# Counting spikes by thresholds: a macaron transformer block with a five-level spike count

## The chip, the cores and the metric

The kernel runs on one core of a Trainium2 chip. The metric is device time in microseconds for one call of the kernel. TensorE is called PE here, VectorE is DVE, ScalarE is ACT, GpSimd is POOL, and SP is the engine that issues the DMAs, as the profile calls them.

## The reference

The input is x, sixteen sequences of 512 positions with 128 channels, in float32. Three residual blocks follow each other, and each begins with a layer norm:

```
x = x + 0.5 * ffn(layernorm(x), W_fc, W_proj)
x = x + attention(layernorm(x), w_qkv, w_out, b_out)      # 16 heads of 64, causal, ALiBi slopes
x = x + 0.5 * ffn(layernorm(x), W_fc, W_proj)

ffn:  h = square(relu(x @ W_fc.T));  y = h @ W_proj.T     # 128 -> 512 -> 128
      mem = 0; count = 0
      repeat 5 times:
          reset = (mem - 1 > 0)
          mem   = 0.9 * mem + y - reset
          count = count + (mem - 1 > 0)
      return count / 5
```

The recurrence sees one number y per element and returns a count from 0 to 5, so each output element is a function of its own y alone.

## The kernel before

The loop runs over 16 batches b, and in each over 8 slots (one pair of heads each) of 6 beats. A place in the program is written (slot, beat). In a beat PE computes a tile of scores (lines 440, 441), DVE adds the bias and takes the maximum (747), ACT takes the exponential (1090), DVE the reciprocal of the row sum (756), and POOL multiplies by it (1274). PE then transposes the probabilities (454) and multiplies them by the values (468).

The two feed-forward blocks and the projections are woven into this as side work. Tables written by hand say in which beat each piece stands: SIDE for PE and ACT, and SPIKE1 and SPIKE3 for the steps of the spike recurrence on DVE. The feed-forward of the next batch and that of the batch before run inside the attention of the current batch. Each engine's instructions run in program order, and semaphores tie the engines together.

Three layer norms end in four tensor_scalar instructions each, which write xn (line 780). PE transposes xn (496), ACT and DVE split it into a high and a low part, and all products of the projections are made of three matmuls from such parts (420, 421, 424).

Ahead of the loop a head does the first feed-forward of batch 0, and behind it a tail does the last one of batch 15. Nothing else is left to overlap there, so both work in two halves of 256 columns, with line 802 and following on DVE:

- PE makes the hidden layer, ACT applies the ReLU (1194 first half, 1198 second half), and the square follows: first half on DVE (967), second half on POOL (1287).
- PE multiplies by W_proj (612), ACT copies the result to ysb (1190).
- DVE runs 13 spike steps per half, those of the second half woven into those of the first with a lead of 7, and adds the count to x (824).

In the head the second layer norm follows (988, 994, 1328, 1330, 1001), then the first projections from `twice_view`, a doubled copy of the first weights (product3, 420 to 424), their high parts on ACT (1237, 1239) and low parts on DVE (1023, 1025). The weights are split on the way: ACT multiplies the query weights by a constant per head (1216, 16 instructions) and makes the high parts (1219 to 1223), DVE makes the low parts of queries and keys (980, in a first piece of 128 columns and a rest of 896), POOL those of values and output (1333, 1335). The function keep_warm (561) issues matmuls whose result nobody reads.

One full-width spike step before:

```
mem, sign, fires = (ysb, 1.0, ALU.is_gt) if n < 3 else (negmem, -1.0, ALU.is_lt)
```

It picks the operand for step n. The steps then go in turn through a comparison added to the count (804), decay and input (807), and the reset (810).

Of the kernel before, what the change touches and what calls it, by code (L numbers as in the profile page):

```python
# [1 line left out]

# [3 lines left out]
ALU = mybir.AluOpType  # L6
# [16 lines left out]
MASKED = 3.0e38  # L23

# [76 lines left out]
SPIKE1 = [(2, 4), (3, 2), (3, 4), (3, 4), (4, 0), (4, 1), (4, 2), (4, 4), (4, 5), (5, 0), (5, 4), (5, 4), (6, 0), (6, 1)]  # L101
SPIKE3 = [(6, 4), (6, 4), (7, 0), (7, 1), (7, 1), (7, 2), (7, 3), (7, 3), (7, 5), (8, 4), (9, 0), (9, 1), (9, 2), (9, 4)]
# [7 lines left out]
def macaron_kernel(nc: bass.Bass, x, w_qkv, w_out, b_out, w_fc, w_proj, out):  # L110
    ctx = ExitStack()
    with ctx:
# [48 lines left out]
        negmem = sb("negmem", [P, N])  # L161
        drive = sb("drive", [P, N])
# [20 lines left out]
        def weights_twice(kind, low, h):  # L183
# [5 lines left out]
        fc_raw, proj_raw = probT[:, 0, :], probT[:, 1, :]  # L189

# [7 lines left out]
        s_wfc_hi, s_wfc_lo, s_wproj_out, s_whi, s_wlo = (  # L198
            sem(n) for n in ("s_wfc_hi", "s_wfc_lo", "s_wproj_out", "s_whi", "s_wlo"))
# [15 lines left out]
        s_scaled, s_wrest = sem("s_scaled"), sem("s_wrest")  # L215
# [201 lines left out]
        def _(pe):  # L417
# [167 lines left out]
            def block_by_halves(w, b, made):  # L585
# [21 lines left out]
                def y_half(half):  # L607
                    for i in range(FC):
                        pe.wait_ge(*((first["hid"], e * FC + i + 1) if half == 0 else (s_hid[w], b * FC + i + 1)))
# [19 lines left out]
            def head():  # L629
# [11 lines left out]
                keep_warm(9, score_bank[1])  # L641
                for half in range(2):
# [4 lines left out]
                    keep_warm(3, score_bank[1])  # L647
                pe.wait_ge(s_xhi[2], 1)
                for m, (h, kind) in enumerate(FIRST):
                    if m < 2:  # L650
                        pe.wait_ge(s_wtwice, m + 3)
                    weights = [twice_view[:, c:c + P] for c in (weights_twice(kind, low, h) for low in range(2))]
                    product3(first_bank[m][:, :], *weights, xa_hi[:, 0, :], xa_lo[:, 0, :],
                             (s_xlo[2], 1) if m == 0 else None).then_inc(s_dup, 1)
# [81 lines left out]
        def _(dve):  # L736
# [47 lines left out]
            spike_ops = 3 * (STEPS - 1) + 1  # L784

            def spike_step(w, b, n, half=None):
# [8 lines left out]
                if n < 2:  # L795
                    dve.wait_ge(s_ysb[w], b * 2 + (1 if half == 0 else 2))
                else:

                    dve.wait_ge(made, base + (n if n % 3 != 1 else n - 1))
                mem, sign, fires = (ysb, 1.0, ALU.is_gt) if n < 3 else (negmem, -1.0, ALU.is_lt)  # L800
                if n == 0:
# [17 lines left out]
            def block_by_halves(dst, src, w, b, done, between={}):  # L819
# [10 lines left out]
                for n in range(spike_ops + lead):  # L830
                    if n < spike_ops:
                        spike_step(w, b, n, 0)
                    if n >= lead:
                        spike_step(w, b, n - lead, 1)
# [540 lines left out]
```

## Time and profile before

| what | value |
|---|---|
| median of 3 runs | 1604.28 us (1604.19 to 1605.71) |
| the profiled execution's own time | 1604.18 us |
| its span, from first to last instruction | 1602.1 us |
| granted TensorE clock, mean | 0.996 |
| PE busy | 1553.9 us (97%) |
| DVE busy | 1291.9 us (81%) |
| ACT busy | 1307.0 us (82%) |
| POOL busy | 961.2 us (60%) |

The profiled execution took 2.1 us more than its span: that part lies before the first and after the last instruction. It is 0.1 us below the median of the runs. Busy shares are means over the whole span; the head and the tail, at either end, have their own limits.

### The profile page before, as it was taken

To read this page: it belongs to the slowest core of one execution; us is meant where nothing else is said; L and a number is where in the kernel's file an instruction comes from. 1 tells how busy PE (TensorE), PEld (TensorE's weight loads), DVE (VectorE), ACT (ScalarE), POOL (GpSimd) and SP (SyncE) were. 2 spreads that over 40 slices of the span, in tenths; PEclk is the share of its full clock that TensorE was granted. 3 is DMA by queue.
4 is the path that set the end of the run, shared out by engine and by line. 5 is a ranking of instruction groups with operands and counts; after the bars stand their busy time and mean duration, and the time that the engine had idled before them with its cause. 6 is when DMAs were issued, how large, how long until landed. Compare 5 with 4: busy or idle time off the path is not lost.

```text
span 1602.1 us, 34004 instructions
## 1 busy us (share of the span) xinstructions
PE 1553.9 (97%) x10365; PEld 1249.5 (78%) x10365; DVE 1291.9 (81%) x4353; ACT 1307.0 (82%) x3496; POOL 961.2 (60%) x1263
## 2 busy tenths in 40 slices
PE   6899999999999999999999999999999999999996
PEld 5777877788787878778788787878778788787785
DVE  7686797878879788797878879788797878978757
ACT  4788888888888888888888888888888888888883
POOL 4656656666566566656666566666656566556562
PEclk9999999999999999999999999999999999999999
DMA  2544544444545444544444545444544445544540
GB/s 88 112 101 101 110 106 106 106 96 105 111 97 117 105 90 103 119 97 106 106 100 103 117 98 109 103 100 103 114 102 103 101 102 109 107 101 93 122 90 14
DMA packets 80051, 163.10 MB, mean 102 GB/s; under 512 B 12800, under 2 KB 30848, under 8 KB 79744
## 3 DMA queue, kind: packets, MB, share of 16 engines
q1 hardware_dynamic: 79872, 160.94, 46.6%
q8 instruction: 85, 1.39, 0.4%
q14 instruction: 94, 0.77, 0.1%
HBM read 6.88 MB, written 4.19 MB: 7 GB/s over the span
## 4 chain that ended last, share of the span: by engine, by line
PE 87%; DVE 8%; issue 2%; POOL 1%; ACT 1%; DMA 0%; DVEq 0%; SPq 0%; ACTq 0%; POOLq 0%
PE bank L454 16%; PE bank L468 14%; PE bank L440 11%; PE bank L441 10%; PE bank L420 7%; PE bank L424 7%; PE bank L421 7%; PE bank L513 7%; DVE xn L780 3%; PE bank L523 2%; PE bank L526 2%; PE bank L524 2%; PE bank L496 2%; DVE negsc L747 1%; POOL rstd L1294 1%
## 5 line engine op out<-in xcount | busy, mean ns | idle before, releaser
L1274 POOL TENSOR_TENSOR prob<-prob,rsum 128x512 f32<-128x512 f32 (+3 forms) x1024 | 769.9, 767 | 485.7 <-DVE rsum L756 483.0
L1090 ACT ACTIVATE prob<-negsc,negmax 128x512 f32<-128x512 f32 (+3 forms) x1024 | 574.3, 563 | 165.1 <-DVE negmax L747 162.7
L747 DVE CUSTOM_DVE_ANT_0 negsc<-bank,dist 128x512 f32<-128x512 f32 (+3 forms) x1024 | 467.1, 475 | 0.0
L1101 ACT COPY probT<-bank 128x512 f32<-128x512 f32 x635 | 349.0, 584 | 22.4 <-PE bank L454 16.5
L440 PE MATMUL bank<-keys,queries 128*128 128x256 f32 (+2 forms) x1024 | 348.0, 351 | 0.5 <-DVE keys L1025 0.3
L454 PE MATMUL bank<-ident,prob 128*128 128x128 f32 x2540 | 347.5, 272 | 0.5 <-POOL prob L1274 0.5
L756 DVE RECIPROCAL rsum<-sums 128x1 f32<-128x1 f32 (+1 forms) x768 | 122.4, 159 | 256.6 <-PE bank L441 244.4
L441 PE MATMUL bank<-keys,queries 128*128 128x256 f32 (+2 forms) x1024 | 319.5, 324 | 0.0
L454 PEld LDWEIGHTS bank<-ident,prob 128*128 128x128 f32 x2540 | 296.5, 140 | 23.5 <-POOL prob L1274 1.0
L468 PE MATMUL bank<-probT,vals 128*64 128x512 f32 x2032 | 301.5, 439 | 2.5 <-DVE queries L873 2.4
L468 PEld LDWEIGHTS bank<-probT,vals 128*64 128x64 f32 x2032 | 134.6, 136 | 161.5 <-issue 124.3
L440 PEld LDWEIGHTS bank<-keys,queries 128*128 128x128 f32 x1024 | 193.2, 189 | 32.8 <-issue 17.4
L441 PEld LDWEIGHTS bank<-keys,queries 128*128 128x128 f32 x1024 | 193.9, 189 | 15.0
L1090 ACT ACTIVATION_READ_ACCUMULATOR prob<-negsc,negmax 128x1 f32 x1024 | 196.0, 191 | 0.0
L1280 POOL TENSOR_TENSOR hid<-hid 128x512 f32<-128x512 f32 x120 | 124.9, 1040 | 23.5 <-ACT hid L1148 23.5
L513 PE MATMUL bank<-wproj,hid 128*128 128x128 f32 x960 | 117.0, 275 | 0.3 <-DVE k_lo L880 0.3
L513 PEld LDWEIGHTS bank<-wproj,hid 128*128 128x128 f32 x960 | 113.7, 192 | 2.2 <-DVE k_lo L880 0.8
L1108 ACT CAST att_hi<-bank 128x512 fp32r<-128x512 f32 x127 | 74.2, 585 | 35.8 <-PE bank L468 35.0
L880 DVE TENSOR_TENSOR k_lo<-bank,keys 128x512 fp32r<-128x512 f32 x127 | 87.5, 689 | 8.6 <-ACT keys L1123 7.9
L804 DVE SCALAR_TENSOR_TENSOR spikes<-negmem,spikes 128x512 f32<-128x512 f32 (+1 forms) x136 | 92.2, 678 | 0.9
L873 DVE TENSOR_TENSOR queries<-bank,queries 128x512 fp32r<-128x512 f32 x127 | 86.4, 680 | 4.8 <-ACT queries L1123 4.2
L865 DVE TENSOR_TENSOR att_lo<-bank,att_hi 128x512 fp32r<-128x512 f32 x127 | 87.1, 685 | 0.0
(146 smaller groups left out, 2455.1 us busy)
## 6 DMA issues: line engine op xcount, KB each, us to landing
queries<-queries SPq DMA_DIRECT2D x381, 256.0 KB, 2.9
keys<-k_lo SPq DMA_DIRECT2D x254, 128.0 KB, 2.7
keys<-keys SPq DMA_DIRECT2D x127, 128.0 KB, 3.1
x_in<-in_L_attn_x_dram SPq DMA_DIRECT2D x16, 256.0 KB, 3.0
out_dram<-x SPq DMA_DIRECT2D x15, 256.0 KB, 3.6
prob<-in_L_attn_w_qkv_dram SPq DMA_DIRECT2D x1, 1536.0 KB, 8.7
prob<-in_L_attn_w_out_dram SPq DMA_DIRECT2D x1, 512.0 KB, 10.2
probT<-in_L_ffn_W_fc_dram SPq DMA_DIRECT2D x1, 256.0 KB, 3.3
```

The costliest lines, as they stand in the source:

```text
L420: pe.matmul(dst, w_hi, m_hi, start=True, stop=False)
L440: pe.matmul(dst, q_hi[:, p % 2, h, rows], keys[:, p % 2, h, 0:width], start=True, stop=False)
L441: mm = pe.matmul(dst, q_lo[:, p % 2, h, rows], keys[:, p % 2, h, 0:width], start=False, stop=True)
L454: mm = pe.transpose(turn_bank[n % 2][:, col:col + P], prob[:, p % 2, h, PCOL[i] + j * P:PCOL[i] + (j + 1) * P], ident[:, :])
L468: mm = pe.matmul(bank[h * DH:(h + 1) * DH, j * P:N], vals[:, (p // 2) % 2, j, (p % 2) * P + h * DH:(p % 2) * P + (h + 1) * DH], probT[:, t ...
L513: mm = pe.matmul(dst[:, t * C:(t + 1) * C], hid[:, i, rows], wproj[:, i, :], start=(i == 0 and t == 0), stop=(i == FC - 1), skip_group_che ...
L747: ins = dve.tensor_tensor_reduce(negsc[:, k % 3, col:col + WIDTH[i]], src, dist[:, N - WIDTH[i]:N], SLOPES[2 * p + h], MASKED, ALU.add, AL ...
L756: dve.reciprocal(rsum[:, p % 2, cols], sums[:, p % 2, cols]).then_inc(s_rsum, 1)
L1090: ins = act.activation(prob[:, p % 2, h, PCOL[i]:PCOL[i] + WIDTH[i]], negsc[:, k % 3, col:col + WIDTH[i]], ACT.Exp, bias=negmax[:, p % 2, ...
L1101: act.copy(probT[:, turn_slot(p, t), :], turn_bank[(len(TRUNS) * p + t) % 2][:, :]).then_inc(s_turned_out, 1)
L1274: ins = pool.tensor_tensor(pr, pr, rsum[:, p % 2, seg:seg + 1].to_broadcast([P, WIDTH[i]]), ALU.mult)
L1280: pool.tensor_tensor(hid[:, i, :], hid[:, i, :], hid[:, i, :], ALU.mult).then_inc(s_hid[w], 1)
```

## The change

The count is a step function of y: it rises by one at each of five values. The program finds these five float32 values by bisection ahead of time, on the host, as constants. DVE then compares y with each level and adds: one tensor_scalar and four scalar_tensor_tensor instructions in place of thirteen steps. The tables SPIKE1 and SPIKE3 shrink from 14 entries to 6, and each entry that stays is a beat that the old table also had.

In head and tail the second half's squares are shared: POOL does parts 0 and 2, DVE does parts 1 and 3 between its spike steps. The two halves of spike steps are no longer woven together: the second half's five follow behind the first half's sum. In the head the multiplication of the query weights moves from ACT (16 instructions of 64 columns) to POOL (one of 1024 columns, by a constant tile that 16 memsets fill, ahead of the square of the second half). The high part of the keys' weights moves ahead of the first copy to ysb, the low parts and the doubled copies move forward, the first projections are made in pairs (two high-input matmuls for each of two tiles, then the two low-input ones), and the warm-up matmuls behind the first half's sum go from 9 to 6.

```diff
+def spike_count(current):
+
+    membrane, count = np.float32(0.0), 0
+    for _ in range(STEPS):
+        fired = np.float32(1.0 if membrane > THRESHOLD else 0.0)
+        membrane = np.float32(np.float32(np.float32(BETA) * membrane + current) - fired * np.float32(THRESHOLD))
+        count += int(membrane > THRESHOLD)
+    return count
...
+LEVELS = [highest_below(count + 1) for count in range(STEPS)]
...
+SPIKE1 = [(2, 4), (3, 4), (4, 2), (5, 0), (6, 0), (6, 1)]
+SPIKE3 = [(6, 4), (7, 1), (7, 3), (8, 4), (9, 2), (9, 4)]
...
+                        elif i % 2 == 0:
+                            pe.wait_ge(s_hid[w], b * FC + i + 2)
+                        else:
+                            pe.wait_ge(s_square, e * FC // 2 + i // 2 + 1)
...
-                keep_warm(9, score_bank[1])
+                keep_warm(6, score_bank[0])
...
-            spike_ops = 3 * (STEPS - 1) + 1
+            spike_ops = STEPS
...
+                    ins = dve.tensor_scalar(spikes[:, cols], ysb[:, cols], LEVELS[0], None, ALU.is_gt)
                 else:
...
+                    dve.wait_ge(made, base + n)
+                    ins = dve.scalar_tensor_tensor(out=spikes[:, cols], in0=ysb[:, cols], scalar=LEVELS[n], in1=spikes[:, cols],
+                                                   op0=ALU.is_gt, op1=ALU.add)
...
+                for n in range(spike_ops):
+                    spike_step(w, b, n, 0)
+                    if n in (1, 3):
+                        square_part(n)
+                finish(0)
+                between()
+                for n in range(spike_ops):
+                    spike_step(w, b, n, 1)
                 finish(1)
...
-                for i in range(FC):
+                for i in (0, 2):
                     pool.wait_ge(s_relu[w], b * FC + (i + 1))
                     half = hid[:, i, HALVES[1]]
-                    pool.tensor_tensor(half, half, half, ALU.mult).then_inc(s_hid[w], 1)
+                    pool.tensor_tensor(half, half, half, ALU.mult).then_inc(s_hid[w], 2)
...
+                for h in range(HEADS):
+                    ins = pool.memset(query_scale[:, h * DH:(h + 1) * DH], -SCALE / SLOPES[h])
...
+                pool.wait_ge(s_wqkv, 16)
+                pool.tensor_tensor(w_raw[:, 0:INNER], w_raw[:, 0:INNER], query_scale, ALU.mult).then_inc(s_scaled, 1)
```

On DVE at the very end of the program, before the change, the last steps of both halves stood like this (L804, L807 and L810 are spike steps, L824 adds a half's count to x):

```order
L804 SCALAR_TENSOR_TENSOR spikes<-negmem,spikes 128x256
L807 SCALAR_TENSOR_TENSOR drive<-negmem,ysb 128x256
L824 SCALAR_TENSOR_TENSOR x<-spikes,x 128x256
L810 SCALAR_TENSOR_TENSOR negmem<-negmem,drive 128x256
```

On DVE at the same place, from the first spike step to the end, the changed program has this (L862 are the two squares, L854 the sums):

```order
L837 TENSOR_SCALAR spikes<-ysb 128x256
L840 SCALAR_TENSOR_TENSOR spikes<-ysb,spikes 128x256
L862 TENSOR_TENSOR hid<-hid 128x256
L840 SCALAR_TENSOR_TENSOR spikes<-ysb,spikes 128x256 x2
L862 TENSOR_TENSOR hid<-hid 128x256
L840 SCALAR_TENSOR_TENSOR spikes<-ysb,spikes 128x256
L854 SCALAR_TENSOR_TENSOR x<-spikes,x 128x256
L837 TENSOR_SCALAR spikes<-ysb 128x256
L840 SCALAR_TENSOR_TENSOR spikes<-ysb,spikes 128x256 x4
L854 SCALAR_TENSOR_TENSOR x<-spikes,x 128x256
```

The place has 14 instructions where 28 were (13 steps and a sum, twice); two of them are squares that came in, and each step now uses the result of the step right ahead of it.

On DVE in the head, from the second half's sum to the low parts of the first projections, the program had this before (L988 and L994 are the norm's statistics, L1001 writes xn, L980 are low parts of weights):

```order
L824 SCALAR_TENSOR_TENSOR x<-spikes,x_in 128x256
L1001 TENSOR_SCALAR xn<-x,meanvar,rstd 128x128 x2
L988 BN_STATS stats<-x 128x6 x2
L994 BN_AGGR meanvar<-stats 128x2 x2
L980 TENSOR_TENSOR wq_lo<-prob,wq_hi 128x128
L980 TENSOR_TENSOR wk_lo<-prob,wk_hi 128x128
L1001 TENSOR_SCALAR xn<-x,meanvar,rstd 128x128 x2
L980 TENSOR_TENSOR wk_lo<-prob,wk_hi 128x896
L1016 TENSOR_TENSOR xa_lo<-bank,xa_hi 128x256 x2
L980 TENSOR_TENSOR wq_lo<-prob,wq_hi 128x896
L1023 TENSOR_TENSOR queries<-bank,queries 128x512
```

On DVE at the same place the changed program has this (L854 is the sum, L1022 and L1028 the statistics, L1035 writes xn, L1013 are the low parts of weights, L1053 and L1059 those of the activations):

```order
L854 SCALAR_TENSOR_TENSOR x<-spikes,x_in 128x256
L1022 BN_STATS stats<-x 128x6 x2
L1035 TENSOR_SCALAR xn<-x,meanvar,rstd 128x128 x2
L1028 BN_AGGR meanvar<-stats 128x2 x2
L1013 TENSOR_TENSOR wq_lo<-prob,wq_hi 128x896
L1035 TENSOR_SCALAR xn<-x,meanvar,rstd 128x128 x2
L1013 TENSOR_TENSOR wk_lo<-prob,wk_hi 128x896
L1053 TENSOR_TENSOR xa_lo<-bank,xa_hi 128x256 x2
L1059 TENSOR_TENSOR queries<-bank,queries 128x512
```

The 896 columns of wq_lo moved from right ahead of the first queries to ahead of the second half's xn, and the two first pieces left this stretch.

On POOL in the head the changed program has this, where before the norm's two instructions and then four squares stood (L1363 fills the constants, L1333 and L1335 are the first norm, L1369 scales the query weights, L1328 squares):

```order
L1360 AFFINE_SELECT dist<-dist 128x512
L1363 MEMSET probT 128x64 x16
L1333 TENSOR_TENSOR vareps<-meanvar,eps 128x4
L1335 TENSOR_TENSOR rstd<-vareps,minus_half 128x4
L1369 TENSOR_TENSOR prob<-prob,probT 128x1024
L1328 TENSOR_TENSOR hid<-hid 128x256 x2
```

The memsets stand ahead of the first norm, and the multiplication of 1024 columns between the norm and the squares.

## Rows read from the trace of the kernel before

**Rows 1.** The page's first section: busy time, share, count of each engine.

```profile
PE 1553.9 (97%) x10365; PEld 1249.5 (78%) x10365; DVE 1291.9 (81%) x4353; ACT 1307.0 (82%) x3496; POOL 961.2 (60%) x1263
```

**Rows 2.** One batch by stretch: length, each engine's busy time (count), clock, DMA.

```profile
200.10:296.60 96.50, 95.63 (x642) 76.98 (x642) 79.92 (x269) 80.86 (x217) 59.72 (x79) 1.00 0.49 105
```

**Rows 3.** PE's waits from 200 to 1500 us: total, times, longest.

```profile
PE bank L496 <- DVE xn L780: 9.8, 14, 0.7
```

**Rows 4.** Timeline of the tail, all engines: start, duration, instruction, idle before.

```profile
1588.01 0.29 DVE L802 TENSOR_SCALAR spikes<-ysb 128x256 f32<-128x256 f32 x1 [1.55 <-ACT ysb L1190]
...
1588.35 3.02 POOL L1287 TENSOR_TENSOR hid<-hid 128x256 f32<-128x256 f32 x4 [6.28 <-ACT hid L1198]
...
1592.17 0.37 ACT L1190 COPY ysb<-bank 128x256 f32<-128x256 f32 x1 [2.82 <-PE bank L612]
...
1597.72 0.42 DVE L804 SCALAR_TENSOR_TENSOR spikes<-negmem,spikes 128x256 f32<-128x256 f32 x1
1598.06 0.42 DVE L807 SCALAR_TENSOR_TENSOR drive<-negmem,ysb 128x256 f32<-128x256 f32 x1
...
1598.97 0.42 DVE L804 SCALAR_TENSOR_TENSOR spikes<-negmem,spikes 128x256 f32<-128x256 f32 x1
1599.43 0.42 DVE L824 SCALAR_TENSOR_TENSOR x<-spikes,x 128x256 f32<-128x256 f32 x1
```

**Rows 5.** DMA issue of the projection weights: count, size, median us to landing.

```profile
prob<-in_L_attn_w_qkv_dram SPq DMA_DIRECT2D x1, 1536.0 KB, 8.7
```

**Rows 6.** Timeline of the head up to the first copy to ysb.

```profile
0.73 0.20 POOL L1309 MEMSET ident<- 128x128 f32 x1 [0.29 <-POOLq L1362]
...
2.31 0.43 SPq L398 DMA_DIRECT2D prob<-in_L_attn_w_qkv_dram  x1
...
5.21 0.20 POOL L1292 TENSOR_TENSOR vareps<-meanvar,eps 128x4 f32<-128x4 f32 x1 [2.78 <-DVE meanvar L765]
...
11.13 1.49 DVE L967 TENSOR_TENSOR hid<-hid 128x256 f32<-128x256 f32 x4 [0.56 <-ACT hid L1194]
...
13.76 0.37 ACT L1190 COPY ysb<-bank 128x256 f32<-128x256 f32 x1 [1.60 <-PE bank L612]
```

**Rows 7.** Timeline of the head from the second half's sum to the scores.

```profile
25.98 0.43 DVE L824 SCALAR_TENSOR_TENSOR x<-spikes,x_in 128x256 f32<-128x256 f32 x1
...
26.84 0.48 DVE L988 BATCH_NORM_STATS2 stats<-x 128x6 f32<-128x128 f32 x2
...
27.51 0.26 DVE L980 TENSOR_TENSOR wq_lo<-prob,wq_hi 128x128 fp32r<-128x128 f32 x1
...
28.84 0.60 DVE L1001 TENSOR_SCALAR xn<-x,meanvar,rstd 128x128 f32<-128x128 f32 x2 [0.86 <-POOL rstd L1330]
29.36 1.08 DVE L980 TENSOR_TENSOR wk_lo<-prob,wk_hi 128x896 fp32r<-128x896 f32 x1
...
29.52 3.17 POOL L1333 TENSOR_TENSOR wv_lo<-prob,wv_hi 128x1024 fp32r<-128x1024 f32 x1 [0.72 <-DVE xn L1001]
...
31.02 2.62 DVE L980 TENSOR_TENSOR wq_lo<-prob,wq_hi 128x896 fp32r<-128x896 f32 x1
...
31.70 0.59 ACT L1237 CAST queries<-bank 128x512 fp32r<-128x512 f32 x1 [1.05 <-PE bank L424]
...
35.02 0.50 PE L440 MATMUL bank<-keys,queries 128*128 128x512 f32 x1 [0.33 <-DVE keys L1025]
```

**Rows 8.** Steady batch: POOL's run of normalisations, and DVE writing xn.

```profile
205.52 2.83 POOL L1274 TENSOR_TENSOR prob<-prob,rsum 128x512 f32<-128x512 f32 x3
...
206.44 2.50 DVE L780 TENSOR_SCALAR xn<-x,meanvar,rstd 128x128 f32<-128x128 f32 x4
```

**Rows 9.** Head by stretches of 1 us, columns as in Rows 2.

```profile
18.00:19.00 1.00, 0.29 (x3) 0.10 (x1) 0.87 (x4) 0.67 (x4) 0.00 (x0) 1.00 0.00 0
...
22.00:23.00 1.00, 0.00 (x0) 0.00 (x0) 0.97 (x4) 1.00 (x3) 0.00 (x0) 0.56 0.00 0
...
28.00:29.00 1.00, 1.00 (x6) 1.00 (x6) 0.16 (x1) 0.58 (x2) 0.73 (x2) 0.52 0.70 208
```

More of the change, by code:

```diff
@@ L23, with highest_below @@
 MASKED = 3.0e38
+def spike_count(current):
[5 more added lines that the diff above has]
+    return count
+def highest_below(count):
+    low, high = 0, 0x7F7FFFFF
+    while high - low > 1:
+        middle = (low + high) // 2
+        if spike_count(np.uint32(middle).view(np.float32)) < count:
+            low = middle
+        else:
+            high = middle
+    return float(np.uint32(low).view(np.float32))
+LEVELS = [highest_below(count + 1) for count in range(STEPS)]
 TILES = [[(1, 3)], [(1, 2)], [(0, 3)], [(0, 2)], [(1, 1), (0, 1)], [(1, 0), (0, 0)]]
@@ L646, in head @@
                     mm.then_inc(s_first_half["xT2"] if half == 0 else s_xT[2], 1)
-                    keep_warm(3, score_bank[1])
+                    keep_warm(3, score_bank[0])
                 pe.wait_ge(s_xhi[2], 1)
[L649 to L654, printed above, removed]
+                for m in range(0, len(FIRST), 2):
+                    for n in (m, m + 1):
+                        h, kind = FIRST[n]
+                        if m == 0:
+                            pe.wait_ge(s_wtwice, n + 3)
+                        high, low = (twice_view[:, c:c + P] for c in (weights_twice(kind, low, h) for low in range(2)))
+                        pe.matmul(first_bank[n][:, :], high, xa_hi[:, 0, :], start=True, stop=False)
+                        pe.matmul(first_bank[n][:, :], low, xa_hi[:, 0, :], start=False, stop=False)
+                    if m == 0:
+                        pe.wait_ge(s_xlo[2], 1)
+                    for n in (m, m + 1):
+                        h, kind = FIRST[n]
+                        high = weights_twice(kind, 0, h)
+                        pe.matmul(first_bank[n][:, :], twice_view[:, high:high + P], xa_lo[:, 0, :],
+                                  start=False, stop=True).then_inc(s_dup, 1)
                 pe.wait_ge(s_wvlo, 1)
@@ L817, in add_spikes, with block_by_halves @@
                                          in1=src, op0=ALU.mult, op1=ALU.add).then_inc(done, 1)
[L819 removed]
+            def block_by_halves(dst, src, w, b, done, between=lambda: None):
                 def finish(half):
@@ L827, in finish, with square_part @@
                         op1=ALU.add).then_inc(s_block_half if half == 0 else done, 1)
-                lead = 7
[L830 to L834, printed above, removed]
-                    if n == spike_ops + 1:
-                        finish(0)
-                    if n in between:
-                        between[n]()
+                def square_part(i):
+                    dve.wait_ge(s_relu[w], b * FC + i + 1)
+                    part = hid[:, i, HALVES[1]]
+                    dve.tensor_tensor(part, part, part, ALU.mult).then_inc(s_square, 1)
+                for n in range(spike_ops):
[6 more added lines that the diff above has]
+                    spike_step(w, b, n, 1)
                 finish(1)
```

96 lines of the change are left out of this document (45 added, 51 removed).

## The prediction, written before the changed kernel was timed

> **What bounds the kernel now.** I read the busy shares of the page first. PE is busy for 97% of the span and DVE for 81% [rows 1], so work taken from DVE shortens the run only where PE waits for DVE. The table by stretch shows where that is. A batch in the middle takes 96.50 us, of which PE works 95.63 [rows 2]: 0.87 us are free, and PE's waits put 9.8 us over 14 times, 0.7 each, on one place, the four instructions that write xn for the second layer norm [rows 3]. The other stages are the head and the tail, where the timeline shows one engine handing over to the next. In the tail DVE's spike steps run alone to the end of the program [rows 4]. In the head they end with the second half's sum at 26.41 us, and a chain of norm, projections and low parts follows up to the first scores at 35.02 [rows 7].
>
> **The sum is made** against the profiled execution's own 1604.18 us, 0.1 below the median of the runs, so a time worked out from it stands for a median within that.
>
> **The loop: 0.** Each of 30 full-width blocks loses 8 of 13 steps, 240 instructions in all. Every beat that keeps a step had one before. The 0.7 us wait at xn stands in beat (6, 4), where the spike steps of both tables come behind xn on DVE, so what is removed isn't in front of it. Those four xn instructions take 2.50 us while POOL works through its own three [rows 8]; in the head a pair of the same kind takes 0.60 with POOL idle [rows 7]. So the wait is the price of the meeting with POOL, which the change leaves in place. The work that hides the removed steps is PE's, 95.63 of 96.50 us. Bounds: nothing, or all 0.7 us of 14 batches, 9.8 us. I take 0, since no removed instruction precedes the wait.
>
> **The tail: -5.0.** Call the first spike step's start 0 (1588.01). Until then nothing changes that has a price: the few full-width steps left over from batch 14 are fewer. Neighbouring steps that don't need each other start 0.34 us apart (1597.72 to 1598.06), and a step that needs the one right ahead of it starts 0.46 behind it (1598.97 to 1599.43) [rows 4]. The short first step takes 0.29, so its dependent starts at 0.33. POOL's four squares take 3.02 us, 0.755 each, as they alternate with DVE's steps [rows 4]; with only two squares, two such pairs remain. The first half on DVE is then: first step 0.33, second step 0.34, square and third step in 2 x 0.755 = 1.51, a latency of 0.12 into the fourth step, which starts at 2.30. The second square follows 0.34 later and ends at 3.06; the fifth step starts at 2.98 and the sum at 3.44.
>
> PE's last product needs that square, where before it needed POOL's, which ended at 1591.37; ACT's copy began 0.80 later, at 1592.17 [rows 4]. So the copy begins at 3.86, ends at 4.23, and the second half starts at 4.28, when DVE has been free since 3.86. Its five steps and the sum form one chain: 0.33 + 4 x 0.46 + 0.42 = 2.59, end at 6.87, which is 1594.88. Before, DVE ended at 1599.43 + 0.42 = 1599.85. The store behind it is the same. The difference is 4.97, say 5.0. Bounds of the sharing with POOL: if it costs nothing the squares are ready some 0.8 earlier, if POOL always goes first some 0.5 later.
>
> The Trainium skill bears on the spacing ("VectorE: DVE Perf Modes", section "The DRAIN you can't avoid"): there a semaphore between two Vector instructions adds nothing to the gap. By that the chain would take 0.12 less per link, and the tail would gain 5.6. The row of this case shows 0.46 against 0.34, and I keep it.
>
> **The head: -3.2.** First a loss. The query weights are now scaled on POOL, in one instruction of 1024 columns. The weights are issued at 2.31 and land 8.7 later, at 11.0 [rows 5, 6]. DVE's first-half squares start at 11.13 and take 1.49 for four [rows 6]; they read two operands from SBUF. Two rows show what such pairs do: POOL's 1024 columns started at 29.52 inside DVE's 1.08 us and ended at 32.69, 2.25 behind DVE's end at 30.44. And DVE's next 896 columns, issued at 31.02, took 2.62 instead of about 1.0: they waited for POOL's end and then worked [rows 7]. So one holds the other up for its whole length. If POOL goes first, four squares start at 13.3 instead of 11.13; if DVE gets one square in, the other three wait until 13.75. PE's last product comes at the same time in both: its quarter before the end waits for the fourth square, and ysb is written 1.8 us later. I take 1.8; bounds 0, if the weights land after the squares, and 2.2.
>
> The Trainium skill states this as a rule ("SBUF — State Buffer", section "SBUF: two separate sides"): the port pair of Vector and GpSimd is locked by one instruction for all of its length. A split of bandwidth instead would double the four squares' 1.49, a loss of 1.5 where the rule gives 1.8.
>
> The first copy to ysb before began at 13.76 [rows 6]; the first step then started at 14.17 and starts now at 15.97. The first half's sum ends as in the tail 3.86 later, 19.84. Statistics, aggregation and a 128-column low part follow, which took from 26.84 to 27.77, 0.93 [rows 7]. The second half's chain of 2.59 then ends at 23.4. It ended at 26.41: 3.0 gained so far.
>
> From that sum to the second half's xn took 2.43 (26.41 to 28.84), with POOL's inverse root in it. The same pieces stand there now, but 896 columns of wq_lo are issued just ahead of POOL's first small instruction and hold it up for about 0.95 (a row of 1.08 less its tail). So xn starts at 26.8, 2.05 earlier than before. A gain is given back here. The first high part of queries on ACT ended at 32.29 (31.70 + 0.59) and ends now at 30.24. Before, DVE couldn't go on then, since wq_lo held it until 33.64 [rows 7]; now that instruction is long done, and the low part starts at once: 33.57 becomes 30.27. From there to the scores at 35.02 everything keeps its length, so the gain is 3.3. The pairs of projections cost nothing: the first result needs five matmuls instead of three, 0.47 more, and the wait for the low input that stood between, 0.46, is covered. I take off 0.1 for POOL's work on the values' weights: 3.2.
>
> Costed at nothing: 16 memsets, which have 2.78 us on POOL ahead of its first norm instruction at 5.21; one of 128 columns took 0.20 [rows 6], so 16 of 64 columns take at most 3.2, and the 0.4 over would go into DVE's wait for the first weights. ACT's 1024-column high part of the keys lies in ACT's 1.60 us of idling before 13.76. If that cover is gone, because the weights land a microsecond later, ysb is late by what is over.
>
> **Sum:** 1604.18 - 5.0 - 3.2 = 1596.0.
>
> **The rivals.**
> - *The scaling misses the squares.* The weights land at 12.7 or later, and the 1.8 us stay: 1594.2. Against it stands the landing at 11.0.
> - *The clock falls in the head.* Before, PE was idle from some point of the slice at 18 us, and its clock was granted at half (1.2 GHz) from the slice at 22 until the one at 28, through which warm-up matmuls ran [rows 9]. Now PE is idle for about 3.2 us between the six warm-ups and the first xn, and 1.7 between the xn halves. If the clock falls there, the 12 matmuls of the first projections run at half speed: the 1.3 us each of a pair's share double, and some of the first scores too, together +3: 1599. For it: fewer warm-ups than before. Against: the idling before the fall was some 4.3 us, and now the warm-ups start with a warm clock.
> - *The loop gives more.* With fewer DVE steps POOL may get ahead and its run of three is over before xn starts. xn falls to 1.2, the wait of 0.7 goes: 9.8 off, 1586.
> - *The other side: the loop loses.* POOL and DVE now meet in another phase at (6, 4), and xn, which slips in between POOL's instructions now, stands behind the whole run: 2.83 + 1.2 = 4.0 instead of 2.50 [rows 8]. That is 1.5 on each of 15 batches, +22: 1618. It decides from 8.2 / 15 = 0.55 us per batch on. Against it: the order on both engines at that beat is unchanged.
> - *The change does half of it.* The head's gain goes to a wait I haven't seen, for instance ACT copying weights while DVE or PE wants a result: 1599.2.
>
> **How the numbers follow.** Forecast 0.50, missed squares 0.13, clock 0.15, loop gives 0.05, loop loses 0.05, half 0.08, and 0.04 for something that leaves no change. The range from 1592.5 to 1600.0 holds the first, second, third and half cases. A measurement of this kernel tells about 0.2%, 3.2 us, from no change. Faster by more than that: the forecast, missed squares, loop gives, and most of clock and half, 0.88; within 0.2%: 0.07; slower 0.05.
>
> **What would show it.** The last DVE instruction 6.9 us behind the tail's first spike step. One POOL instruction of about 2.2 us from 11.0, with DVE's squares ending near 14.7 instead of 12.62. PE's first scores near 31.8. A middle batch of 96.5 us, with DVE's busy time down by about 12. Wrong would be a batch length that moves by over 0.1, a granted clock of 0.5 between 24 and 32 us, or a wait of PE for ACT in the head.

## The result, and the profile after

| | before | after |
|---|---|---|
| median | 1604.28 us (1604.14 to 1605.71, taken with the changed kernel) | 1597.57 us (1597.34 to 1597.81, 5 runs) |
| ratio | | 0.9954, 95% interval 0.9943 to 0.9965 |
| span of the profiled execution | 1602.1 us | 1595.6 us |

The changed kernel is faster by 6.7 us, where 8.2 were forecast. The first section of the page after answers to [rows 1]:

```profile
PE 1553.5 (97%) x10359; PEld 1249.6 (78%) x10359; DVE 1107.8 (69%) x4085; ACT 1303.9 (82%) x3481; POOL 941.0 (59%) x1276
```

DVE has lost 184 us of work, and the time has moved by 6.7. The same batch by stretch as in [rows 2], and PE's waits in the loop as in [rows 3], say why:

```profile
200.10:296.60 96.50, 95.63 (x642) 76.99 (x642) 68.42 (x254) 80.83 (x217) 58.31 (x79) 1.00 0.49 105
```

```profile
PE bank L522 <- DVE xn L820: 9.9, 14, 0.8
```

The batch has the same length and the same PE work, with DVE at 68.42 us instead of 79.92, and the wait at xn is still there. So the time came from the ends. The tail after, on DVE, POOL and ACT (start, duration, instruction, idle before it), against [rows 4]:

```profile
1586.53 0.29 DVE L837 TENSOR_SCALAR spikes<-ysb 128x256 f32<-128x256 f32 x1 [1.55 <-ACT ysb L1226]
1586.86 0.43 DVE L840 SCALAR_TENSOR_TENSOR spikes<-ysb,spikes 128x256 f32<-128x256 f32 x1
1586.93 1.57 POOL L1328 TENSOR_TENSOR hid<-hid 128x256 f32<-128x256 f32 x2 [6.34 <-ACT hid L1235]
1587.20 0.83 DVE L862 TENSOR_TENSOR hid<-hid 128x256 f32<-128x256 f32 x1
...
1589.16 0.42 DVE L862 TENSOR_TENSOR hid<-hid 128x256 f32<-128x256 f32 x1
...
1590.39 0.37 ACT L1226 COPY ysb<-bank 128x256 f32<-128x256 f32 x1 [2.53 <-PE bank L643]
1590.79 0.29 DVE L837 TENSOR_SCALAR spikes<-ysb 128x256 f32<-128x256 f32 x1 [0.41 <-ACT ysb L1226]
1591.12 1.80 DVE L840 SCALAR_TENSOR_TENSOR spikes<-ysb,spikes 128x256 f32<-128x256 f32 x4
1592.95 0.43 DVE L854 SCALAR_TENSOR_TENSOR x<-spikes,x 128x256 f32<-128x256 f32 x1
```

From the first step to the end of the last instruction it is 6.85 us (1586.53 to 1593.38), where it was 11.84 (1588.01 to 1599.85): 5.0 gained. The head after, on the engines that hand over to each other, against [rows 6, 7]:

```profile
10.62 3.62 DVE L1000 TENSOR_TENSOR hid<-hid 128x256 f32<-128x256 f32 x4 [0.56 <-ACT hid L1230]
11.00 2.62 POOL L1369 TENSOR_TENSOR prob<-prob,probT 128x1024 f32<-128x1024 f32 x1 [4.51 <-DMA prob<-in_L_attn_w_qkv_dram]
...
13.96 1.84 PE L643 MATMUL bank<-wproj,hid 128*128 128x128 f32 x8 [1.64 <-DVE hid L1000]
...
16.24 0.29 DVE L837 TENSOR_SCALAR spikes<-ysb 128x256 f32<-128x256 f32 x1 [1.80 <-ACT ysb L1226]
...
23.36 0.43 DVE L854 SCALAR_TENSOR_TENSOR x<-spikes,x_in 128x256 f32<-128x256 f32 x1
...
24.88 1.06 DVE L1013 TENSOR_TENSOR wq_lo<-prob,wq_hi 128x896 fp32r<-128x896 f32 x1
25.04 0.95 POOL L1375 TENSOR_TENSOR vareps<-meanvar,eps 128x2 f32<-128x2 f32 x1 [2.54 <-DVE meanvar L1028]
...
26.80 0.60 DVE L1035 TENSOR_SCALAR xn<-x,meanvar,rstd 128x128 f32<-128x128 f32 x2 [0.86 <-POOL rstd L1377]
...
32.16 0.69 DVE L1059 TENSOR_TENSOR queries<-bank,queries 128x512 fp32r<-128x512 f32 x1 [3.10 <-ACT queries L1278]
...
33.63 0.50 PE L466 MATMUL bank<-keys,queries 128*128 128x512 f32 x1
```

The first scores stand at 33.63 instead of 35.02, a gain of 1.4. The parts add up: 5.0 in the tail, 1.4 in the head and 0.1 between them (1552.90 us from the first scores to the tail's first step, 1552.99 before) are the 6.5 by which the span fell. Half a microsecond of the head's 1.4 is luck: DVE's first-half squares start at 10.62 here and at 11.13 before, though nothing ahead of them was changed that could bring them forward, and in a second trace of the same program they start at 11.46 (experiment 5). Counted from the squares' start the first scores come 23.01 us later, where it was 23.89: 0.9 gained. The stretches of 1 us show what cost the head the rest. Behind the length and the comma stand PE, PEld, DVE, ACT and POOL busy, then the granted clock:

```profile
13.00:14.00 1.00, 0.04 (x1) 0.04 (x1) 1.00 (x2) 0.00 (x0) 0.62 (x1) 1.00 0.19 55
14.00:15.00 1.00, 1.00 (x6) 1.00 (x7) 0.44 (x2) 0.00 (x0) 0.00 (x0) 0.62 0.00 0
...
23.00:24.00 1.00, 0.00 (x0) 0.00 (x0) 0.93 (x3) 0.08 (x1) 0.00 (x0) 1.00 0.00 0
24.00:25.00 1.00, 0.14 (x1) 0.14 (x2) 1.00 (x7) 0.00 (x0) 0.00 (x0) 0.74 0.04 13
25.00:26.00 1.00, 1.00 (x6) 1.00 (x7) 0.94 (x1) 0.37 (x1) 0.95 (x1) 0.50 0.75 222
...
30.00:31.00 1.00, 1.00 (x4) 0.73 (x3) 0.00 (x0) 0.00 (x0) 1.00 (x2) 0.50 0.00 0
31.00:32.00 1.00, 1.00 (x5) 0.82 (x4) 0.00 (x0) 0.46 (x1) 1.00 (x1) 0.84 0.02 8
```

TensorE's clock was granted at half, 1.2 GHz, from about 24.5 to 31.3 us, just while PE made the first projections, and once before, from 14.2 to 17.7. Both times PE had stood nearly still: waiting for the squares (1.64 us), and waiting for the first xn (2.90 us).

### The profile page after: what moved, and what is told of

Same layout as the page of the kernel before. It is cut to its first block, busy times and chain, and to the rows that moved or that the text cites. A ratio compares the mean times of both kernels' runs of the same rounds, so it can differ in the third digit from the quotient of the medians.

```text
span 1595.6 us, 33728 instructions
## 1 busy us (share of the span) xinstructions
PE 1553.5 (97%) x10359; PEld 1249.6 (78%) x10359; DVE 1107.8 (69%) x4085; ACT 1303.9 (82%) x3481; POOL 941.0 (59%) x1276
## 4 chain that ended last, share of the span: by engine, by line
PE 87%; DVE 8%; issue 2%; POOL 1%; ACT 1%; DMA 0%; DVEq 0%; SPq 0%; ACTq 0%; POOLq 0%
PE bank L480 16%; PE bank L494 14%; PE bank L466 11%; PE bank L467 10%; PE bank L446 7%; PE bank L450 7%; PE bank L447 7%; PE bank L539 7%; DVE xn L820 3%; PE bank L549 2%; PE bank L552 2%; PE bank L550 2%; PE bank L522 2%; DVE negsc L787 1%; POOL rstd L1335 1%
## 5 line engine op out<-in xcount | busy, mean ns | idle before, releaser
L1315 POOL TENSOR_TENSOR prob<-prob,rsum 128x512 f32<-128x512 f32 (+3 forms) x1024 | 749.4, 747 | 505.8 <-DVE rsum L796 501.9
L1321 POOL TENSOR_TENSOR hid<-hid 128x512 f32<-128x512 f32 x120 | 124.7, 1039 | 23.5 <-ACT hid L1184 23.5
L840 DVE SCALAR_TENSOR_TENSOR spikes<-ysb,spikes 128x512 f32<-128x512 f32 (+1 forms) x136 | 99.1, 729 | 0.4
```

What stands on the lines that cost most here:

```text
L1315: ins = pool.tensor_tensor(pr, pr, rsum[:, p % 2, seg:seg + 1].to_broadcast([P, WIDTH[i]]), ALU.mult)
L1321: pool.tensor_tensor(hid[:, i, :], hid[:, i, :], hid[:, i, :], ALU.mult).then_inc(s_hid[w], 1)
```

## The experiments

Each kernel was timed in 5 rounds against the kernel before on the same chip. Unless said otherwise an edit is made to the changed kernel. Experiments 1 to 4, 5 to 8, 9 and 10, and 11 and 12 each had a chip of their own, on which the kernel before took 1605.01, 1604.64, 1604.85 and 1604.71 us; across these groups only ratios, or stretches of traces, can be compared.

**1. The loop.** The head and the tail keep the levels, and the loop gets back its thirteen steps and its old tables.

```diff
-SPIKE1 = [(2, 4), (3, 4), (4, 2), (5, 0), (6, 0), (6, 1)]
+SPIKE1 = [(2, 4), (3, 2), (3, 4), (3, 4), (4, 0), (4, 1), (4, 2), (4, 4), (4, 5), (5, 0), (5, 4), (5, 4), (6, 0), (6, 1)]
...
+            loop_ops = 3 * (STEPS - 1) + 1
```

> The changed kernel with the old thirteen steps and their old tables in the loop; head and tail keep the levels. Theory (PE hides the loop's spike steps, the gain lies in the ends): DVE busy rises back by about 180 us and the time stays that of the changed kernel, 1597.6 within 0.5. Rival (the loop's relief is part of the gain): 1601 or more, the loop giving half of the 6.7 us.

Measured: 1598.76 us (1596.56 to 1599.2), ratio 0.9956 [0.9943, 0.9968], no different from the change's own 0.9954. DVE's busy time went back to 1281.7 us, and the length of the batch and PE's wait at xn stayed as they were:

```profile
200.10:296.60 96.50, 95.63 (x642) 76.96 (x642) 79.94 (x270) 80.82 (x217) 59.64 (x79) 1.00 0.49 105
```

```profile
PE bank L524 <- DVE xn L822: 9.9, 14, 0.8
```

So the eight steps per block that the loop loses are worth nothing that the ratio shows. The time itself lies above the range expected, on a chip where the kernel before was 0.7 slower too. In the trace the first scores to the tail's first step take 1553.88 us, 1.0 more than in the changed kernel; but the kernel before, with the same thirteen steps, took 1552.99. A worth of a few tenths in the last batch stays possible: PE's last two xn stand 72.2 us apart here and 72.3 in the kernel before, 71.8 in the changed kernel.

**2. The squares.** POOL scales the query weights only when DVE has made the first half's squares.

```diff
+                pool.wait_ge(s_first_half["hid"], FC)
                 pool.tensor_tensor(w_raw[:, 0:INNER], w_raw[:, 0:INNER], query_scale, ALU.mult).then_inc(s_scaled, 1)
```

> The changed kernel, where POOL scales the query weights only when DVE has squared the four parts of the first half. Theory (POOL's 1024 columns hold three of DVE's squares, PE stands still for 1.6 us and its clock falls to half in the head's second half): the four squares take 1.5 us again instead of 3.6, the first copy to ysb starts about 2 us earlier, PE's clock stays at full until the first half's sum, and 1.8 to 2.5 us of the head come back, 1595.1 to 1595.8, unless the clock falls again ahead of the first projections. Rival (the path goes through POOL's later work, so the scaling only moves): 1597.4 to 1597.8.

Measured: 1596.89 us (1596.46 to 1597.25), 0.9946 [0.9934, 0.9959]. The ratio does not tell it from the change; the trace does.

```profile
11.42 1.49 DVE L1000 TENSOR_TENSOR hid<-hid 128x256 f32<-128x256 f32 x4 [0.55 <-ACT hid L1230]
13.08 2.38 POOL L1370 TENSOR_TENSOR prob<-prob,probT 128x1024 f32<-128x1024 f32 x1 [6.57 <-DVE hid L1000]
...
22.29 0.43 DVE L854 SCALAR_TENSOR_TENSOR x<-spikes,x_in 128x256 f32<-128x256 f32 x1
```

The squares take 1.49 us again instead of 3.62, the second half's sum comes 1.07 earlier, and the first scores stand at 32.61, 1.02 earlier. But the squares also start 0.80 later in this execution, at 11.42. Counted from their start the scores come after 21.19 us instead of 23.01: 1.8 are won back. The clock stayed at 1.00 around 14 us, and fell to 0.50 around 24 us all the same; the time expected, 1595.1 to 1595.8, was meant for a head without that fall.

**3 and 4. The clock.** Longer warm-ups fill PE's pauses behind the first half's sum and between the halves of xn; once by themselves, and once with experiment 2's wait.

```diff
-                keep_warm(6, score_bank[0])
+                keep_warm(18, score_bank[0])
...
-                    keep_warm(3, score_bank[0])
+                    keep_warm(9 if half == 0 else 3, score_bank[0])
```

> The changed kernel with 18 instead of 6 warm-up matmuls behind the first half's sum and 9 instead of 3 between the two halves of xn, so that PE has no pause of 3 us there. Theory (the clock fell at 24.5 us, and the first projections at half clock cost about 1.9 us): granted clock 1.0 from 22 to 33 us, the first low part of queries starts 3.5 instead of 5.4 us behind the second half's xn, 1595.7. Rival (added matmuls only stand in the way of the transposes, or the low part waits for another engine): 1597.6 or above.

> Both edits together: scaling behind the first half's squares, and 18 and 9 warm-up matmuls. Theory: the two losses add, 1593.4 to 1594.0. Rival (one loss hides the other, since both are the same stretch of PE's clock): no better than the better one of the two alone.

Measured: 1596.31 us (1595.75 to 1597.34), 0.9943 [0.9931, 0.9956], and with the wait 1595.18 us (1594.92 to 1597.23), 0.9940 [0.9926, 0.9953]. The second one's head:

```profile
25.57 0.60 DVE L1035 TENSOR_SCALAR xn<-x,meanvar,rstd 128x128 f32<-128x128 f32 x2 [0.87 <-POOL rstd L1378]
...
29.20 0.69 DVE L1059 TENSOR_TENSOR queries<-bank,queries 128x512 fp32r<-128x512 f32 x1 [1.37 <-ACT queries L1278]
...
30.68 0.50 PE L466 MATMUL bank<-keys,queries 128*128 128x512 f32 x1
```

```profile
25.00:26.00 1.00, 1.00 (x10) 0.87 (x8) 0.43 (x2) 0.00 (x0) 0.53 (x1) 1.00 0.00 0
```

The clock is 1.00, and from the second half's xn to the first scores it takes 5.11 us. In the changed kernel it took 6.83 (26.80 to 33.63), in experiment 2, with the squares mended and the clock at half, 6.87 (25.74 to 32.61). The half clock costs 1.7 us there. The two losses do add in the trace (from the squares' start to the scores 19.43 us, 3.6 less than in the changed kernel), but the time expected, 1593.4 to 1594.0, was missed by over a microsecond: the squares started 0.6 later than in the first trace, and the way from the scores to the tail took 0.6 more, with no fall of the clock in it. By itself the warm-up put the first scores at 30.97, but the time fell by less, because the clock fell at another place, in the first batch:

```profile
40.00:41.00 1.00, 0.06 (x1) 0.00 (x0) 1.00 (x2) 0.21 (x1) 0.81 (x1) 1.00 0.67 148
...
42.00:43.00 1.00, 1.00 (x5) 0.90 (x4) 0.00 (x0) 1.00 (x5) 0.38 (x1) 0.50 0.54 117
```

From the first scores to the tail's first step it was 1554.46 us there, 1.6 more than in the changed kernel, of which 1.2 lie ahead of 110 us, where the fall is.

**5. The changed kernel once more,** beside experiments 6 and 7.

> The changed kernel itself, unchanged, beside the others on one chip, as their yardstick: 1597.0 to 1598.5. In the trace, if the clock's fall in the head is a matter of the pauses and not of chance, the granted clock is again 0.5 from about 14.5 to 17.5 and from about 24.5 to 31 us, and the first scores start near 33.6.

Measured: 1597.97 us (1597.61 to 1599.0), 0.9958 [0.9944, 0.9971]. This time POOL's 1024 columns got in ahead of all four squares:

```profile
11.20 2.37 POOL L1369 TENSOR_TENSOR prob<-prob,probT 128x1024 f32<-128x1024 f32 x1 [4.64 <-DMA prob<-in_L_attn_w_qkv_dram]
11.46 3.40 DVE L1000 TENSOR_TENSOR hid<-hid 128x256 f32<-128x256 f32 x4 [0.56 <-ACT hid L1230]
```

The clock did not fall at 14 us, although PE had waited longer for the squares (1.93 against 1.64), and fell at 26.3 instead of 24.5; the half clock then lasted until 33, over the second pair of projections too. The first scores came at 34.38, 0.75 later than in the first trace, and only 0.6 earlier than in the kernel before. The same program went through the head in another way and ended within 0.4 us of the first time. In all five traces with six warm-ups (the change, and experiments 1, 2, 5 and 7) the clock fell between 23.5 and 26.3 us; near 14 us it fell in the change, 1 and 7, and not in 3 and 5, whose programs are the same up to there.

**6. The levels alone.** The kernel before with five levels and the short tables, and nothing of the rearrangement: squares, weaving, weights, projections and the number of warm-ups as before (the warm-ups write to another bank).

```diff
...
-            spike_ops = 3 * (STEPS - 1) + 1
+            spike_ops = STEPS
...
+                    ins = dve.scalar_tensor_tensor(out=spikes[:, cols], in0=ysb[:, cols], scalar=LEVELS[n], in1=spikes[:, cols],
+                                                   op0=ALU.is_gt, op1=ALU.add)
```

> The kernel before with only the five levels in place of the thirteen steps (and their tables); order of the head, squares of the second half on POOL and the two halves woven with the lead of 7 stay as before; 9 warm-ups, written to another bank. Theory (the levels carry the gain and the rearrangement of the head gives and takes): tail 4.7 us shorter, since POOL's squares end at the same time and the second half's chain takes 2.6 us; head 3 us shorter, held by ACT's weight work that ends near 25.6; together 1596.5, no worse than the changed kernel. Rival (the rearrangement is needed for the head's gain): 1599 or more.

Measured: **1595.23 us** (1594.43 to 1595.65), 0.9939 [0.9926, 0.9951]; below the changed kernel on the same chip, 1597.97, in all five runs of each. Its head:

```profile
11.11 1.50 DVE L986 TENSOR_TENSOR hid<-hid 128x256 f32<-128x256 f32 x4 [0.56 <-ACT hid L1213]
...
21.27 0.43 DVE L843 SCALAR_TENSOR_TENSOR x<-spikes,x_in 128x256 f32<-128x256 f32 x1
...
26.95 1.92 DVE L999 TENSOR_TENSOR wq_lo<-prob,wq_hi 128x896 fp32r<-128x896 f32 x1
...
28.80 0.68 DVE L1042 TENSOR_TENSOR queries<-bank,queries 128x512 fp32r<-128x512 f32 x1
...
30.26 0.50 PE L469 MATMUL bank<-keys,queries 128*128 128x512 f32 x1
```

The first scores come 4.8 us earlier than before, where 3 were expected, and the tail takes 7.29 us, 4.55 less. So the rearrangement costs the head 3.4 us (33.63 against 30.26) and gives the tail 0.4. Counted from the squares' start, which differs by 0.5 between the two traces, it costs 3.86 (23.01 against 19.15; 22.92 in experiment 5). Experiments 2 and 4 split the 3.86: 1.82 for the squares behind POOL's scaling, 1.76 for the clock (21.19 to 19.43), and 0.28 left for all the rest.

**7. Sharing the squares.** All four squares of the second half go back to POOL, in head and tail.

```diff
...
-                    if n in (1, 3):
-                        square_part(n)
...
-                for i in (0, 2):
+                for i in range(FC):
```

> The changed kernel with all four squares of the second half on POOL again, in head and tail. Theory (sharing them brings the second half's input forward by a few tenths): the copy to ysb of the second half starts 0.3 to 0.6 us later in the tail, and the time rises by 0.3 to 1.0 over the changed kernel beside it. Rival (DVE's own squares only delay its steps): no change or a gain.

Measured: 1597.66 us (1596.97 to 1598.24), 0.9954 [0.9942, 0.9967]. The time does not tell it from the change; the rise of 0.3 to 1.0 did not show. The trace tells them apart: POOL's four squares take 3.14 us, the second copy to ysb starts 4.76 us behind the first instead of 4.33, and from the first step to the end it is 7.28 us (1586.35 to 1593.63) instead of 6.86.

**8. The inverse root ahead of the 896 columns.** To experiment 4: DVE makes the rest of wq_lo behind the second xn and the rest of wk_lo behind xa_lo, and POOL's values' low part waits for both.

> Late scaling and more warm-ups as before, and the 896 columns of the queries' low weights moved from ahead of the second half's xn to behind it, those of the keys behind the activations' low parts, and POOL's work on the values' weights behind both. Theory (the 896 columns hold up POOL's small instruction by 0.95 us): POOL's first instruction of the pair takes 0.3 instead of 0.95, xn of the second half starts 0.9 earlier, and 0.4 of it reach the first scores, the rest going to PE's wait for the values' low weights: about 0.4 below the kernel with both edits. Rival (POOL's later work is the path): no gain or a loss of up to 1.

Measured: 1595.78 us (1594.26 to 1597.73), 0.9943 [0.9931, 0.9956]. POOL's small instruction took 0.19 us instead of 0.95, and xn came 0.8 earlier behind the sum. Then PE waited for POOL, ahead of the scores:

```profile
24.03 0.19 POOL L1376 TENSOR_TENSOR vareps<-meanvar,eps 128x2 f32<-128x2 f32 x1 [2.54 <-DVE meanvar L1028]
...
30.99 0.94 PE L587 MATMUL bank<-ident 128*128 128x128 f32 x6 [0.98 <-POOL wv_lo L1382]
31.68 0.48 PE L466 MATMUL bank<-keys,queries 128*128 128x512 f32 x1
```

The gain was given back: the scores are 1.0 later than in experiment 4, 0.8 counted from the squares' start.

**9 and 10. Building on the levels alone.** Experiment 6 with the change's tail; and the same with other moves in the head, of which the one that matters is DVE's:

```diff
-                weights_low(0, wq_hi, wq_lo, others, s_wrest)
                 for m, (h, kind) in enumerate(FIRST):
+                    if m == 2:
+                        weights_low(0, wq_hi, wq_lo, others, s_wrest)
```

> The kernel of the run before with five levels alone (1595.2 us), plus the changed kernel's tail: squares of the second half shared between POOL and DVE, the halves' steps not woven. Theory (the change's tail is worth little over the levels themselves, and all of the head's rearrangement costs time): from the tail's first step to DVE's end 6.85 us instead of 7.3, first scores still near 30.3 us, time 1594.8 us, 1594.0 to 1595.6. Rival (the sharing was worth more, and the levels alone got their 9 us elsewhere): 1592 to 1593.

> As the run beside it, with three moves in the head and without the scaling on POOL: ACT makes the keys' high part ahead of the first copy to ysb, the doubled copies ahead of the values' high part, and the output's high part behind xa_hi; DVE makes the rest of wq_lo behind the first two low parts of the projections; POOL's wo_lo waits for that. Theory (the chain of ACT's weight copies, then DVE's 896 columns held by POOL, bound the head of the levels-alone kernel): xa_hi starts near 25.2 us instead of 25.89, the low part of the first queries near 27.3 to 27.6 instead of 28.80, the first scores near 29.6 instead of 30.26, time 1594.1 us, 1593.2 to 1595.0. Rival (a different engine takes over, DVE with the rest of wq_lo ahead of the scores, or the clock falls because PE idles longer before the first product): first scores at 30.3 or later, no gain over the run beside it, 1594.8 to 1596.5.

Measured: 1594.81 us (1594.13 to 1597.75), 0.9936 [0.9922, 0.9949], and 1596.02 us (1594.0 to 1597.19), 0.9944 [0.9932, 0.9957]. The ninth's tail takes 6.85 us, as forecast. The tenth gained nothing: the rival held, as PE waited for the moved wq_lo ahead of the scores (0.68 us), and its clock fell as well, so that what the moves are worth with the clock up is not shown. The ninth's profiled execution was its slowest, 1597.75 us, and its head has the instructions of experiment 6, some 0.3 us later, but another clock:

```profile
22.58 0.44 PE L681 MATMUL bank<-ident,xn 128*128 128x128 f32 x2 [1.86 <-DVE xn L1043]
...
25.06 0.69 PE L681 MATMUL bank<-ident,xn 128*128 128x128 f32 x2 [1.36 <-DVE xn L1043]
...
32.28 0.48 PE L469 MATMUL bank<-keys,queries 128*128 128x512 f32 x1
```

```profile
24.00:25.00 1.00, 0.00 (x0) 0.00 (x0) 0.60 (x3) 1.00 (x2) 0.36 (x1) 0.64 0.36 108
25.00:26.00 1.00, 0.94 (x5) 0.94 (x6) 1.00 (x2) 1.00 (x4) 0.92 (x1) 0.50 0.00 0
```

The same two pauses of PE, 1.86 and 1.36 us long, stand in experiment 6 (1.86 and 1.37), and there the clock stayed at 1.00. The scores are 2.0 later here, 1.7 counted from the squares' start. The clock fell again at 41 us, and from the first scores to the tail it took 1.7 us more than in the repetition below, so the two falls make all but 0.3 us of the difference.

**11 and 12. Is it the single execution?** Experiment 9 once more, and the same with longer warm-ups.

```diff
-                keep_warm(9, score_bank[0])
+                keep_warm(16, score_bank[0])
...
-                    keep_warm(3, score_bank[0])
+                    keep_warm(7 if half == 0 else 5, score_bank[0])
```

> The kernel of the five levels and the shared tail once more, unchanged. In its profiled execution the clock fell in the head (0.50 from 25 to 31 us) and it took 1597.75 us; its other four took 1594.1 to 1594.9, and the profiled execution of the levels alone, the same head, kept 1.00 and took 1595.3. Theory (whether the clock falls in the head is a matter of the single execution, worth some 3 us): times again in two groups, near 1594.5 and near 1597.5, the profiled one in the upper group if its clock between 24 and 31 us is 0.50 and in the lower if it is 1.00. Rival (the slow time had another cause): a profile with a clock of 0.50 and a time near 1594.5, or the reverse.

> The kernel beside it with longer warm-ups in the head alone: 16 calls in place of 9 behind the first half's sum, 7 in place of 3 between the halves, 5 in place of 3 behind the second. Theory (the clock falls because PE pauses near 21 and 24 us; bridging the pauses keeps it at 1.00 in every execution): 1.00 in all windows from 20 to 32 us, first scores near 30.3 us, times 1594.0 to 1595.5 in all five, median 1594.4. Rival (the warm-ups delay what stands behind them on PE, or the slow executions come from elsewhere): first scores at 31 or later, or one or two executions in five above 1596.

Measured: 1595.32 us (1594.04 to 1598.53), 0.9943 [0.9931, 0.9956]; its profiled execution took 1594.04, with the clock at 1.00 from 14 to 31 us and the first scores at 30.28. So one program took 1594.04 us with the clock up and 1597.75 with it down. Its five times were not two clean groups (1594.04, 1594.23, 1595.32, 1595.52, 1598.53). The mean granted clock of each execution goes with them. Over the ten executions of experiments 9 and 11 it was 0.999 in four (1594.04 to 1594.24 us), 0.997 or 0.998 in four (1594.81 to 1595.52) and 0.995 in two (1597.75 and 1598.53). The twelfth: **1594.72 us** (1593.52 to 1595.31), 0.9935 [0.9922, 0.9949], all five below 1595.4. Its head kept 1.00 from 20 to 31 us; the fall at 41 us came there too,

```profile
41.00:42.00 1.00, 0.92 (x5) 0.95 (x6) 0.41 (x5) 0.55 (x3) 0.82 (x1) 0.50 0.86 184
```

and from the first scores to the tail's first step it took 1.1 us more than in the eleventh (1553.94 against 1552.86). It has the lowest ratio of all, 0.9935 against the changed kernel's 0.9954; neither its lead over 6 (0.9939) nor that over 9 (0.9936) can be told from nothing.

## Why the prediction was right in sign and 1.6 us off

| step | forecast | measured | again (experiment 5) |
|---|---|---|---|
| loop | 0 | -0.1 | -0.4 |
| tail | -5.0 | -5.0 | -5.0 |
| head: first-half squares start at | 11.13 | 10.62 | 11.46 |
| head: first spike step at | 15.97 | 16.24 | 16.47 |
| head: second half's sum ends | 23.4 | 23.79 | 23.80 |
| head: second half's xn at | 26.8 | 26.80 | 26.82 |
| head: low part of queries at | 30.27 | 32.16 | 32.23 |
| head: the term | -3.2 | -1.4 | -0.6 |

**The loop** was right, and for the reason given: experiment 1 put the removed steps back, and the ratio, the batch and the wait stayed. Removing what doesn't precede the wait leaves the wait.

**The tail** was right to 0.02 us (6.87 forecast, 6.85 measured), step by step. Four dependent steps take 1.80 us and the sum starts 1.83 behind the first of them, 0.457 per link. The Trainium skill's page "VectorE: DVE Perf Modes", section "The DRAIN you can't avoid", says that a semaphore adds nothing to the gap. For steps that wait for the one right ahead, the 0.34 between independent steps in [rows 4] against these 0.457 disagrees, and the measurement decides. The sharing of the squares is worth 0.42 to 0.44 by experiments 7 and 9; most of the tail's gain is the shorter count.

**The head's term was mis-sized, and the part of it that failed is the stretch behind the second half's xn.** The forecast had the low part of the first queries 3.5 us behind xn and said that from there everything keeps its length. It was 5.4 behind it, because the clock was at half while the projections ran. With the clock up (experiment 4) it was 3.6. That the clock falls in the head was the rival rated at 0.15, with PE idle between the warm-ups and the first xn as its cause, and a clock of 0.5 between 24 and 32 us was the prediction's own sign of being wrong. This happened, at 1.7 to 1.9 us where the rival had put about 3. What spoke against it in the text, shorter idling than the kernel before's 4.3 us (3.8 by [rows 9], from 18.29 to 22.12), was a poor guide: 2.90 us of waiting in the changed kernel went with a fall, and so did two pauses of 1.86 and 1.36 in experiment 9, while the same pauses in experiments 6 and 11 went without. For the levels' own head, what the forecast took as one outcome per kernel differs between executions of one kernel. For the changed kernel's head no trace with six warm-ups kept its clock. That the pause causes the fall is made likely by experiments 3, 4 and 8, where longer warm-ups bridged it and the clock stayed up in the head, one trace of each.

**Up to xn the sum came out right, but misses cancelled in it, one by luck.** The squares started 0.51 earlier than the 11.13 that the forecast counted from. From their start to the second half's sum it took 13.17 us, where 12.3 were forecast, 0.9 late: POOL's scaling made the squares 2.13 longer, and the first fall of the clock made PE's second eight matmuls take 1.84 us (13.96), against 1.13 for the first eight. In experiment 5, without that fall, the same stretch took 12.34. The norm behind it was 0.4 shorter than the 3.4 allowed. The forecast had added the whole 0.95 for which the 896 columns hold up POOL's small instruction; it took 0.95 in all, and it had taken 0.35 before:

```profile
27.68 0.35 POOL L1328 TENSOR_TENSOR vareps<-meanvar,eps 128x2 f32<-128x2 f32 x1 [1.63 <-DVE meanvar L994]
```

The loss at the squares was priced at 1.8, and mending it gave back 1.8 counted from their start. But the length by itself was 2.13, and not all of that came back, because the scaling met another instruction instead: in experiment 2 DVE's 128-column low part of the keys took 2.20 us (13.41 to 15.61), where it takes 0.28 in the changed kernel, and the first step stands right behind it, at 15.54.

Both ways in which one holds up the other were seen: two squares were done here when POOL's 1024 columns held the third for 2.57 us, all four stood behind them in experiment 5, and POOL's small instruction stood behind DVE's 896 columns until they ended (25.99 against 25.94). The Trainium skill's page "SBUF — State Buffer", section "SBUF: two separate sides", has this as an exclusive lock of the shared ports, held for the whole instruction. The 0.95 us of an instruction that takes 0.19 without a neighbour (experiment 8) agrees with that.

The other rivals: the scaling did not miss the squares, as the weights landed at 11.0. The loop neither gave nor lost.

## What to carry to other kernels

When an engine is off the critical path, taking work from it pays only at the ends of the program, where it is alone: here some 185 us of DVE work were worth 9.4 in experiment 6, of which 4.8 came before the first scores and 4.55 in the tail. Take such a gain by itself first, and rearrange afterwards: moving weights' work to POOL and ahead in time put a long two-operand instruction in front of DVE's squares and let PE pause, and cost 3.4 to 3.9 us of head for 0.4 of tail. When two traces are compared, count from an event that neither edit can move: the start of the squares alone differed by 0.8 us between two executions of one program. Before a burst of matmuls look at the granted clock in the stretches around it in more than one execution, and price the burst at both levels.

## What was not expected of the hardware

- The same program takes the head with the clock at 1.00 in one execution and at 0.50 in another, 1594.04 against 1597.75 us. What decides it stays open: the pauses of PE in both were the same to 0.01 us.
- The clock can also fall at 41 us in the first batch, behind two waits of PE of some 1.5 us each; it did in experiments 3, 9 and 12, and in no other trace, though PE waits as long there in 4 and 11. From the first scores to PE's use of xn near 110 us it took 77.54 us without that fall (kernel before, experiments 4 and 11) and 78.6 to 79.5 with it, so it costs 1.1 to 2.0 us. No run here bridged that pause.
- At half clock the warm-up matmuls that are to keep the clock up do harm: the six behind the last xn took 1.49 us instead of 0.83, and the projections are queued behind them. In the changed kernel xa_hi was ready at 28.55 us and the first projection started at 29.08; in experiment 4 it followed at once (27.07 and 27.12). The pitch of a 512-column matmul was 0.43 us instead of 0.23.
